# Attention with routed experts: statistics of two batches moved into the ramp, roots by Newton steps on GpSimd, and counts over tiles summed by TensorE

### What does this kernel compute?

```python
x = L0_attn_x                                  # (4, 512, 256)
xn = _layernorm(x, axis=-1)                    # (x - mean) / sqrt(var + 1e-5)
# attention
q = (xn @ wq).reshape(B, T, H, Dh)
c_kv = xn @ w_down                             # latents, 128 wide
k, v = split((c_kv @ w_up).reshape(B, T, H, 2 * Dh))
q, k = _apply_rope(q, 0), _apply_rope(k, 0)
attn = softmax(causal(einsum('bqhd,bkhd->bhqk', q, k) * scale))
attention = einsum('bhqk,bkhd->bqhd', attn, v).reshape(B, T, H * Dh) @ wo
# experts
scores = sigmoid(xt @ gate_w.T)                # 2048 tokens x 8 experts
top_scores, top_idx = top_k(scores, 2)
top_scores = 2.5 * top_scores / (sum(top_scores) + 1e-20)
routed = sum over the two picks of top_score * expert(xt)
shared = silu(xt @ sw1) * (xt @ sw3) @ sw2
return x + attention + routed + shared
```

### Which lines change?

- Ahead of the steps VectorE works out the statistics of batches 0 and 1 alone, each with a root by ScalarE, then normalises batch 1, then takes the statistics of batch 2. Those of batch 3 follow inside step -4. For batches 2 and 3 the inverse root is a guess from the bits by VectorE and three Newton steps on GpSimd. Batch 2 is normalised in the middle of step -3.
- In step -4 the latents of batch 0 come ahead of the first query projection, on TensorE and on ScalarE. ScalarE runs one Tanh on zeros ahead of the steps. The shared expert's weights are split in two halves with a wait for each, one ahead of the latent rows and one behind them.
- TensorE adds up the counts: 16 matmuls with ones, each shifted by one tile more, accumulate into the bank of the ranks, in place of one matmul of counts. The scan on VectorE falls away.
- The low parts of three half experts, those of steps 0 to 2, are made by GpSimd; before, VectorE made them at the head of steps 1 to 3.
- The split of the second pair's attention weights moves from step 2 to step 1.

```diff
+        def projections(s):
+            q, r = prep(s)
+            return 1 if s == 1 else q if r == 2 and q > 1 else None
...
+        BY_POOL = tuple(n for s in range(PICK_AT, PLACE_AT + 1) for n in part_steps(s))
...
 # TensorE
-                pe.matmul(rank_bank[:, 0:TT * E], before[:, :], chosen[:, :], start=True, stop=True)
-                pe.matmul(rank_bank[:, TT * E:2 * TT * E], ones[:, :], chosen[:, :], start=True,
-                          stop=True).then_inc(rank_ok, 1)
+                pe.matmul(rank_bank[:, 0:TT * E], before[:, :], chosen[:, :], start=True, stop=False, skip_group_check=True)
+                for d in range(1, TT + 1):
+                    last = pe.matmul(rank_bank[:, d * E:TT * E + E], ones[:, :], chosen[:, 0:(TT + 1 - d) * E],
+                                     start=False, stop=d == TT, skip_group_check=True)
+                last.then_inc(rank_ok, 1)
...
+                if s == -LEAD:
+                    pe.wait_ge(wd_lo_ok, 2)
+                    latent(0, latent_bank)
                 project(s + 4, 0)
                 if s == -LEAD:
-                    batch_latents(s - 1)
+                    latent_rows(0)
...
 # ScalarE
+            std_of(1)
             ac.wait_ge(ld_a, 16)
             ac.activation(wa_hi[:, 0, :], raw_a[:, 0:WUV], ACT.Copy).then_inc(wa_hi_ok, 1)
             m_parts(1, 0, f_bank[:, :])
-            std_of(1, slice(NT, TT))
+            ac.wait_ge(zero_ok, 2)
+            ac.activation(std[:, 2 * NT:TT], g[:, 0:2 * NT], ACT.Tanh)
...
+                if s == -LEAD:
+                    latent(b1, latent_bank)
                 swap(s + 4, 0)
                 if s == -LEAD:
-                    shared_parts()
-                    batch_latents(b1)
+                    shared_parts(0)
+                    latent_rows(b1)
+                    shared_parts(1)
...
 # GpSimd
+            def inverse_std():
+                v, r, m = (rstd[:, k, 2 * NT:TT] for k in range(3))
+                pool.wait_ge(guess_ok, 1)
+                for n in range(3):
+                    step(pool.tensor_tensor(m, r, r, ALU.mult))
+                    step(pool.tensor_tensor(m, m, v, ALU.mult))
+                    step(pool.tensor_scalar(m, m, -0.5, 1.5, ALU.mult, ALU.add))
+                    pool.tensor_tensor(v if n == 2 else r, m, r, ALU.mult).then_inc(newton_ok, 1)
+                    pool.wait_ge(newton_ok, n + 1)
+            def expert_parts(n):
+                pool.wait_ge(part_hi_ok, n + 1)
+                c = PART[n % 2]
+                pool.tensor_tensor(raw_f[:, c].bitcast(F32R), raw_f[:, c], f32(split[:, 0:c.stop - c.start]),
+                                   ALU.subtract).then_inc(pool_lo_ok, 1)
...
                 sin_product(s + 3, 1)
+                if s == 1 - LEAD:
+                    pool.wait_ge(xn_ok, 3 * NT)
...
                 if s == -LEAD:
                     shared_parts()
-                if r == 2:
-                    weights_low(q)
+                    inverse_std()
+                for n in part_steps(s):
+                    if n in BY_POOL:
+                        expert_parts(n)
+                if projections(s):
+                    weights_low(projections(s))
...
 # VectorE
+            def guess_std():
+                t = slice(2 * NT, TT)
+                v, r = (rstd[:, k, t] for k in range(2))
+                ve.wait_ge(inv_step, B)
+                step(ve.tensor_scalar(v, mv[:, t, 1], EPS, None, ALU.add))
+                ve.tensor_scalar(r.bitcast(I32), v.bitcast(I32), -0.5, 1597463007.0, ALU.mult, ALU.add).then_inc(guess_ok, 1)
...
             variance(1)
+            guarded(1)
             for k in range(KD):
                 x_low(0, k, s_bank[k])
+            m_parts(1, 0, f_bank[:, :])
+            inverse_std(1)
+            normalised(1)
             variance(2)
-            variance(3)
-            guarded(1, slice(NT, TT), B)
-            m_parts(1, 0, f_bank[:, :])
-            inverse_std(1, slice(NT, TT))
-            normalised(1)
...
-            def place_counts():
-                ve.wait_ge(rcopy_ok, 1)
-                step(ve.tensor_copy(scan[:, 0, TT + 1:2 * TT, :], count[:, 0:TT - 1, :]))
-                for n, d in enumerate((1, 2, 4, 8)):
-                    step(ve.tensor_tensor(scan[:, (n + 1) % 2, TT:2 * TT, :], scan[:, n % 2, TT:2 * TT, :],
-                                          scan[:, n % 2, TT - d:2 * TT - d, :], ALU.add))
             def place_tiles():
-                step(ve.tensor_tensor(best_e[:, 0:E], scan[:, 0, 2 * TT - 1, :], count[:, TT - 1, :], ALU.add))
-                ve.tensor_tensor(score[:, :, :], scan[:, 0, TT:2 * TT, :], rank, ALU.add)
-                step(ve.tensor_tensor(work[:, :, :], best_e[:, 0:E].unsqueeze(1).to_broadcast(all_t),
+                ve.wait_ge(rcopy_ok, 1)
+                step(ve.tensor_tensor(work[:, :, :], count.unsqueeze(1).to_broadcast(all_t),
                                       flat(steps_r[:, :, :]).unsqueeze(2).to_broadcast(all_t), ALU.is_gt))
...
             def expert_parts(n):
+                if n in BY_POOL:
+                    return
                 ve.wait_ge(part_hi_ok, n + 1)
...
+                if s == 1 - LEAD:
+                    ve.wait_ge(newton_ok, 3)
+                    normalised(2)
                 row_max(s + 2, 2)
...
                 if s == -LEAD:
                     batch_latents(b1)
+                    variance(3)
+                    guess_std()
...
                     x_low(b, 0, u_bank)
                     x_low(b, 1, pt_bank)
-                    if b + 1 < B:
-                        normalised(b + 1)
+                    if b == 2:
+                        normalised(3)
```

More of the change, by code:

```diff
@@ L168, in moe_attention_kernel @@
         ld_table, ld_a = sem("ld_table"), sem("ld_a")
+        ld_up = sem("ld_up")
         ld_raw, st_part = sem("ld_raw"), [sem(f"st_part{n}") for n in range(3)]
@@ L176, in moe_attention_kernel @@
         stats, var_ok, std_ok = sem("stats"), sem("var_ok"), sem("std_ok")
-        inv_step = sem("inv_step")
+        inv_step, guess_ok, newton_ok, pool_step = sem("inv_step"), sem("guess_ok"), sem("newton_ok"), sem("pool_step")
         xn_ok, xt_ok, xhi_ok, xlo_ok = sem("xn_ok"), sem("xt_ok"), sem("xhi_ok"), sem("xlo_ok")
@@ L189, in moe_attention_kernel @@
         m_ok, m_hi_ok, m_lo_ok = sem("m_ok"), sem("m_hi_ok"), sem("m_lo_ok")
+        pool_lo_ok = sem("pool_lo_ok")
         part_hi_ok, part_lo_ok = sem("part_hi_ok"), sem("part_lo_ok")
@@ L208, in moe_attention_kernel @@
         wd_r = probs[:, 1, 0:D].rearrange("p (k n) -> p k n", k=KD)
-        scan = xs[:, :, :].rearrange("p a d -> p (a d)")[:, 0:2 * 2 * TT * E].rearrange("p (a t e) -> p a t e", a=2, e=E)
         route_m = ysb[:, :, :].rearrange("p a d -> p (a d)")
         score, work = (route_m[:, n * TT * E:(n + 1) * TT * E].rearrange("p (t e) -> p t e", t=TT) for n in (2, 3))
-        ranks_of = route_m[:, 0:2 * TT * E]
+        ranks_of = route_m[:, 0:TT * E + E]
         latent_bank = rank_bank = out_bank[0][:, :, :].rearrange("p n d -> p (n d)")
@@ L257, in moe_attention_kernel @@
         for e in (E, *range(E)):
-            RAW_DMAS.append(RAW_DMAS[-1] + 2 * len(cuts(e * HID, HID, 2 * P)))
+            RAW_DMAS.append(RAW_DMAS[-1] + (2 * len(cuts(e * HID, HID, 2 * P)) if e < E else 0))
             RAW_DMAS.append(RAW_DMAS[-1] + sum(n * len(cuts(e * HID + a, m, P)) for n, a, m in ((1, 0, P), (2, P, REST))))
@@ L312, in expert_up @@
                         sp.dma_start(up[:, :, w, a - e * HID:z - e * HID],
-                                     src[:, :, at:at + z - a]).then_inc(ld_raw, 16)
+                                     src[:, :, at:at + z - a]).then_inc(ld_raw if e < E else ld_up, 16)
             def expert_down(e):
@@ L363, in expert_step @@
                     sp.dma_start(to[:, 0, c], f32(split[:, 0:c.stop - c.start])).then_inc(st_part[0], 16)
-                    sp.wait_ge(part_lo_ok, n)
+                    by_pool = sum(m < n for m in BY_POOL)
+                    if n - 1 in BY_POOL:
+                        sp.wait_ge(pool_lo_ok, by_pool)
+                    else:
+                        sp.wait_ge(part_lo_ok, n - by_pool)
                     sp.dma_start(to[:, 1, c], raw_f[:, c]).then_inc(st_part[(n - 1) % 2 + 1], 16)
@@ L367, in expert_step @@
                     if n == 0:
-                        sp.wait_ge(sh_hi_ok, 1)
-                        sp.wait_ge(sh_lo_ok, 1)
+                        sp.wait_ge(sh_hi_ok, 2)
+                        sp.wait_ge(sh_lo_ok, 2)
                     if n >= 2:
@@ L648, in expert_output @@
                 pe.wait_ge(glo_ok, f + 1)
+                if f == 0:
+                    pe.wait_ge(sh_hi_ok, 2)
+                    pe.wait_ge(sh_lo_ok, 2)
                 if t is not None:
@@ L675, in batch_latents @@
                     return
-                if b == 0:
-                    pe.wait_ge(wd_lo_ok, 2)
-                need(pe, ctlo_ok, b)
```

(73 more changed lines are left out.)

### What did one profiled run look like?

How to read it: one execution, slowest core, us unless ns; L and a number is a source line. 1 busy time by engine, 2 the same in 40 slices (tenths; PEclk the granted TensorE clock), 3 DMA queues, 4 the chain that set the end, 5 groups by cost and what they waited for, 6 DMA issues and landing times.

```text
span 734.9 us, 15636 instructions
## 1 busy us (share of the span) xinstructions
PE 696.6 (95%) x4515; PEld 625.8 (85%) x4515; DVE 631.9 (86%) x1763; ACT 604.5 (82%) x1511; POOL 542.9 (74%) x498
## 2 busy tenths in 40 slices
PE   4788979999999999999999999999999999999985
PEld 3777867988888999999999999999999999988875
DVE  6577889999998888889888988898889888888885
ACT  3666757888878999899989899988998899988872
POOL 2544547788777788878888878877897888886890
PEclk9999999999999999999999999999999999999999
DMA  9543522444334364656456554755566555512103
GB/s 298 173 159 110 190 82 89 130 156 144 110 104 157 120 167 120 182 155 157 121 141 205 134 154 128 205 135 149 135 164 172 149 136 129 149 12 62 59 4 111
DMA packets 65507, 100.28 MB, mean 136 GB/s; under 512 B 9648, under 2 KB 38928, under 8 KB 65424
## 3 DMA queue, kind: packets, MB, share of 16 engines
q1 hardware_dynamic: 58272, 89.96, 39.7%
q0 software_dynamic: 7152, 9.34, 7.7%
HBM read 70.50 MB, written 28.78 MB: 135 GB/s over the span
## 4 chain that ended last, share of the span: by engine, by line
PE 71%; DVE 13%; ACT 5%; issue 5%; POOL 4%; DMA 1%; DVEq 0%; ACTq 0%; POOLq 0%
PE qk_proj L457 14%; PE u_acc L457 13%; PE scores L457 13%; PE out_acc L457 10%; PE ffn L457 9%; PE probs_t L560 7%; DVE acc L1283 2%; POOL swapped L938 2%; POOL rot L946 2%; DVE rot L1228 2%; ACT swapped L780 2%; DVE rot L1235 2%; DVE pt_lo L1259 1%; PE ffn L641 1%; PE ffn L615 1%
## 5 line engine op out<-in xcount | busy, mean ns | idle before, releaser
L938 POOL TENSOR_TENSOR swapped<-swapped,sin_t 128x512 f32<-128x512 f32 x128 | 167.5, 1309 | 132.2 <-DVE rot L1235 105.3
L953 POOL TENSOR_TENSOR qk_lo<-rot,qk_hi 128x512 fp32r<-128x512 f32 x128 | 164.3, 1294 | 11.3 <-ACT qk_hi L789 9.2
L1259 DVE TENSOR_TENSOR pt_lo<-probs_t,pt_hi 128x512 fp32r<-128x512 f32 x238 | 117.6, 494 | 49.4 <-ACT pt_hi L811 48.7
L800 ACT ACTIVATE probs<-scores,nbias 128x512 f32<-128x512 f32 (+3 forms) x256 | 135.1, 528 | 28.3 <-DVE nbias L1244 26.9
L780 ACT ACTIVATE swapped<-qk_proj 64x512 f32<-64x512 f32 x256 | 151.9, 593 | 6.3 <-PE qk_proj L457 1.6
L811 ACT ACTIVATE pt_hi<-probs_t 128x512 fp32r<-128x512 f32 x238 | 105.0, 441 | 32.7 <-PE probs_t L560 21.5
L1244 DVE CUSTOM_DVE_ANT_0 scores<-scores,mask 128x512 f32<-128x512 f32 (+3 forms) x256 | 125.3, 489 | 3.7 <-PE scores L457 1.6
L1283 DVE SCALAR_TENSOR_TENSOR acc<-out_acc,rsum,acc 128x256 f32<-128x256 f32 x256 | 111.1, 476 | 3.8 <-PE out_acc L457 2.0
L560 PE MATMUL probs_t<-ident,probs 128*128 128x128 f32 x604 | 106.1, 275 | 6.7 <-DVE pt_lo L1259 6.5
L1228 DVE TENSOR_TENSOR rot<-qk_proj,cos_t 128x512 f32<-128x512 f32 x128 | 87.5, 683 | 10.0 <-ACT swapped L780 9.1
L560 PEld LDWEIGHTS probs_t<-ident,probs 128*128 128x128 f32 x604 | 75.6, 140 | 22.9 <-issue 6.9
(11 more groups left out here) (189 smaller groups left out, 1918.6 us busy)
## 6 DMA issues: line engine op xcount, KB each, us to landing
wt<-expert_parts SPq DMA_DIRECT2D x39, 704.0 KB, 4.4
wt<-expert_parts SPq DMA_DIRECT2D x39, 512.0 KB, 3.9
raw_a<-in_attn SPq DMA_DIRECT2D x8, 768.0 KB, 5.3
xs_sorted<-u_lo SPq DMA_DIRECT2D x3, 1677.0 KB, 8.0
xs<-xs_sorted SPq DMA_DIRECT2D x39, 129.0 KB, 2.5
expert_parts<-split SPq DMA_DIRECT2D x8, 352.0 KB, 2.2
expert_parts<-raw_f SPq DMA_DIRECT2D x8, 352.0 KB, 2.4
ys_tokens<-mask SPq DMA_DIRECT2D x1, 2176.0 KB, 7.5
```

The lines of the kernel that those rows point to most:

```text
L800: ac.activation(probs[:, m % 2, PR_AT[i]:PR_AT[i] + n], s_bank[i % 2][:, 0:n], ACT.Exp, bias=nbias[:, m % 2, i:i + 1], scale=-1.0, accum_o ...
L938: pool.tensor_tensor(swapped[:, which, :], swapped[:, which, :], sin_t[:, :], ALU.mult).then_inc(sinm_ok[which], 1)
L953: pool.tensor_tensor(qk_lo[:, m % 2, which, :], rot[:, which, :], f32(qk_hi[:, m % 2, which, :]), ALU.subtract).then_inc(rlo_ok[which], 1)
L1259: ve.tensor_tensor(pt_lo[:, c], turn_bank(m, j)[:, 0:n], f32(pt_hi[:, c]), ALU.subtract).then_inc(ptlo_ok, 1)
```

### How fast was the old version?

| | before |
|---|---|
| median of 3 runs | 737.48 us |
| profiled execution, its own time | 736.77 us |
| profiled execution, span | 734.9 us |
| TensorE busy | 696.6 us (95%) |
| VectorE busy | 631.9 us (86%) |
| ScalarE busy | 604.5 us (82%) |
| GpSimd busy | 542.9 us (74%) |
| granted TensorE clock, mean | 0.995 of full speed |

### Faster or slower?

The kernel now needs 0.58% less time.

The changed kernel takes 731.2 us (median of 8 runs, 730.8 to 734.6). The kernel before, run beside it on the same chip, takes 736.5 us (8 runs). The ratio is 0.9942, with a 95% interval from 0.9927 to 0.9956: 4.3 us faster by the ratio, 3.2 to 5.4 us by its interval. The two medians lie further apart, 5.3 us, because the changed kernel's eight runs fall in two clusters, five from 730.8 to 731.3 us and three from 733.4 to 734.6 us; their mean is 732.1 us. What follows goes by the ratio. The forecast was 732.2 us.

What follows compares the result with a forecast made beforehand. TensorE was taken as nearly always busy from about 120 us, with other engines setting the pace only in ramp and routing, VectorE in the latter. 737.5 - 2.2 (ramp) - 3.1 (routing) = 732.2 us, range 729.0 to 735.8 us.

Steps and rivals of the forecast that it cites:

- The latents ahead of the query projection: In the ramp: TensorE's first place needs only VectorE's low parts, ready by about 12.9 us, not GpSimd's weight split; gains about 1.4 us.
- The table load: In the ramp: ScalarE's table load of 1.28 us, ahead of the first Tanh, moves into idle time; 1.3 us more.
- The Newton steps: In the ramp: GpSimd's twelve small steps end near 28 us; if late, they hold up rotations and normalising in step -3.
- The ramp's whole term: Up to the routing: 2.2 us counted as saved, from TensorE's earlier start and ScalarE's table load, against some added VectorE work.
- The routing: VectorE sets the end; scan (2.0 us) and three low parts (2.5 us) fall away; of 4.5 us, 3.1 us is counted.
- The block of step 2: VectorE's routing block, before TensorE's transposes at 95.64 us: the scan from 91.71 to 93.68 us falls away (2.0 us).
- The low part in step 3: One of three low parts of 0.6 to 1.1 us that VectorE loses in the routing, 2.5 us in all.
- GpSimd's extra work: Extra subtractions in the routing, near 1.4 us each, may delay a rotation; with late Newton steps the kernel takes 739 us.
- The sixteen matmuls: In the routing: sixteen short matmuls cost TensorE about 1 us, in a step in which it has idle time.

### Why was the prediction right, and which of its terms were off?

**The main cause.** The change is faster because it shortens two stretches in which TensorE waits for other engines: the ramp (up to about 60 us) and the routing (about 60 to 120 us). TensorE's wait for ScalarE and VectorE behind the first latents (3.1 us, with a table load of 1.28 us in it) fell to 1.7 us or less, its wait for GpSimd's weight split (1.7 us) went, and its longest wait behind the routing block of VectorE went from 2.6 to 1.4 us. From 120 to 700 us TensorE is busy for 576.4 of 580 us, and little is lost again: the lead, which is how far the changed kernel's trace is ahead at the same instruction, was 4.5 us at 110 us and still 4.3 us at the last head, at 720 us. The prediction reasoned so, and forecast 732.2 us; measured were 731.2 us, a ratio of 0.9942. As a saving it forecast 5.3 us (2.2 in the ramp, 3.1 in the routing), and 4.3 us came (3.2 to 5.4 us). By the medians it is 5.3 us as well (736.5 and 731.2 us), but that agreement rests on five of the eight runs, as the other three lie 2 to 4 us higher. Both terms that make up the 5.3 us had errors, told below. Neither part does it alone. With the ramp part alone the kernel was 1.5 us faster than before (0.8 to 2.3 us), with the routing part alone 1.8 us (0.6 to 2.9 us), with both 4.3 us (3.2 to 5.4 us).

**The latents ahead of the query projection.** The prediction said that with the latents in the first place TensorE would no longer wait for GpSimd's split of the weights, and so gain 1.4 us. The wait did go: TensorE's first long product started 1.27 us earlier. But only 0.5 us of it were left 12 matmuls later, when the latent rows started at 18.09 us against 18.57 us. This term was mis-sized, 0.5 us against 1.4 us. In both executions matmuls of 512 columns started 0.43 us apart at first and 0.23 us apart later, and the slow pace ended near the same time, 17.0 us before and 17.5 us after, wherever the work stood. 512 columns in 0.43 us are those of 1.2 GHz; the profile's column of the granted clock shows 1.00 there, so the pace has to be read from the matmuls. The earlier start bought matmuls at half pace.

**How much that pace varies.** In three executions of kernels with this ramp (the scan put back, the low parts put back, one Newton step) the same twelve matmuls ran at the full pace from the first one, in 3.3 us in place of 5.1 us. Their first heads came 1 to 2 us earlier. The changed kernel's eight runs lie in two clusters, five from 730.8 to 731.3 us and three from 733.4 to 734.6 us; the profiled one, with the slow start, is of the upper. Of the three quick ones, two were the fastest run of their kernel (of twelve and of six). With the ramp alone and with the weights' split put back the traced execution started slow and lay above its kernel's median. That the start explains the clusters is likely, but was not shown, since only one execution of each kernel has a trace. The Trainium skill, on the page "TensorE: Matmul & The Clock Gate" (Part 1: The HAM clock gate), says that the same kernel can begin with different numbers of slow matmuls from one run to the next; this ramp, seen with 5.1 us and with 3.3 us, agrees.

**The table load.** The prediction counted 1.3 us for moving ScalarE's table load into idle time. The load now ran at 13.13 us, ahead of the steps. The first Tanh that the routing needs followed ScalarE's copy directly at 21.42 us, and the low parts of batch 0's latent rows ended at 22.36 us against 24.25 us. Of these 1.9 us, 0.5 us are TensorE's earlier start, and of the rest, 1.4 us, the table load is 1.28 us. This step was right. It also took away something that the prediction did not mention: before, TensorE had no work from 22 to 24 us and half the clock from 23.9 to about 27 us, and in the changed kernel's trace it kept the full clock there. What that is worth can't be told from the next wait.

**The Newton steps.** The inverse roots of batches 2 and 3 come from twelve small steps on GpSimd. The prediction put their end near 28 us, about when batch 2 is wanted, and charged nothing for it by name. They ended at 28.3 us, and VectorE had waited for them for 0.87 us. Then it normalised four tiles in 2.44 us where 1.38 us is usual, beside GpSimd's product with the sines, which had waited too and started at 28.41 us, and GpSimd's next sum waited for VectorE until 30.89 us. The chain of waits runs through all of this, and between the end of batch 0's latents (22.36 us) and the rotation at 34.77 us the lead fell from 1.9 to 1.3 us. With one Newton step in place of three, the wait was gone and the four tiles took 1.38 us. That kernel measured 0.9915 of the one before. But the stretch from batch 0's latents to the first head was no shorter there (36.8 against 36.0 us, with half the clock from 20 to 26.6 us), and its four runs lie where the five faster runs of the changed kernel lie. So what the Newton steps cost the whole kernel stays open. The ramp's whole term was 2.2 us in the prediction and 1.3 us in the trace, 1.5 us with the ramp alone; it was too large, yet inside that run's interval.

**The routing.** The prediction said that VectorE sets the end there, took 4.5 us off its blocks, and counted 3.1 us. In the traces the lead grew by 3.3 us between the first and the fifth head, and the kernel with all of the routing part undone was 2.7 us slower than the changed one by the ratios. Putting the scan alone back cost 3.0 us, putting the low parts alone back 1.1 us, so the scan is the larger item. Undoing single parts adds up to more than undoing all; the scan put back by itself meets GpSimd's weight split, which undoing all moves away (1.83 us for an addition of 0.30 us). A difference of two such ratios is also uncertain by more than 1 us. In pieces, from the two traces: step 1 gained 0.7 us from the low part that left VectorE and lost 0.55 us again, the most of it because ScalarE now splits the second pair's weights there (0.86 us at 82.36 us). From the reciprocal of the third head's softmax sums to the next rotation of a key it took 3.36 us, with that split back in step 2 2.93 us, and before the change 2.81 us. The block of step 2 gave 1.3 us of the 2.8 us that were taken out of it. The low part in step 3 gave its full 1.1 us, and 0.7 us came from the clock, which the prediction did not count. That 3.1 us came so near the trace's 3.3 us is in part luck: the prediction took 1.4 us off for delays that it did not size, the delays came elsewhere, and the clock gave some of them back.

**What ate half of step 2.** In that block a sum of 16 elements took 1.27 us in place of 0.18 us while GpSimd subtracted a weight tile from 89.85 to 91.75 us, and a comparison of 128 elements took 0.67 us in place of 0.28 us while GpSimd made a low part from 88.18 to 89.90 us. Together they are the 1.5 us that are missing (2.8 less 1.3 us). The prediction expected GpSimd's extra work to delay rotations; it delayed VectorE itself, by 1.1 us through the split that moved and by 0.4 us through the new low part. With the split back in its old step that sum took 0.19 us, and another tiny sum one step later took 1.73 us. With the low parts back on VectorE the comparison took 0.28 us. The Trainium skill, on the page "SBUF — State Buffer" (Who interferes with whom), says that a VectorE instruction with two inputs from SBUF can't run beside a GpSimd instruction that reads SBUF, and that the one that starts first keeps the other out until it is done; the sum ended with GpSimd's instruction in the changed kernel (91.77 and 91.75 us) and with the split in its old step (103.42 and 103.39 us), which agrees. So does a case in which VectorE was not held: two updates of `acc`, whose other input is in PSUM, took 0.88 us beside GpSimd's low part (88.59 us) and 0.88 us before the change with GpSimd idle.

**What gave back some.** The prediction missed a gain. Before the change, TensorE had 1.0 us of work between 92 and 95 us, and then was granted 0.57 of its clock on average from 95 to 99 us. In the changed kernel's trace it kept the full clock. Between the low parts of transposes behind VectorE's block (95.21 and 92.48 us) and the next rotation of a key (103.18 and 99.77 us) the code is the same, and the lead grew from 2.73 to 3.41 us: 0.7 us. It isn't sure to happen: with the routing part alone, whose VectorE block is the same, the clock fell to half from 97 to 100.4 us all the same and a query projection took 2.56 us in place of 1.4 us; with the scan put back TensorE had no work for 3 us and the clock fell too.

**The sixteen matmuls.** Expected to cost 1 us in idle time, they took 0.70 us of TensorE's time, and no wait behind them shows in the chain.

### What carries over to other kernels?

A block of small VectorE operations that stands between a busy TensorE and its next work is worth shortening even by tenths of a microsecond each, and a running sum over tiles can be had from TensorE for a fraction of the time (0.7 us for sixteen matmuls in place of 2.0 us of copies and adds). Work moved to GpSimd isn't free for VectorE: lay the long GpSimd instruction where VectorE reads PSUM (two such operations took 0.88 us with and without it) or is idle, since here a 0.2 us operation on two SBUF inputs that met it lasted until it ended (1.27 and 1.73 us). And for a gain of half a per cent look at several executions: a trace of one may hold a slow start of TensorE or a fall of its clock worth 1 to 2 us, and another execution of the same code may not have it.

### What did the hardware show that was not expected?

- TensorE's first twelve matmuls of 512 columns took 5.1 us in one execution and 3.3 us in another of the same ramp, and the earlier start of the work did not move the end of the slow pace (17.0 and 17.5 us). With the routing part alone they began 0.23 us apart, at 14.2 us, and were 0.43 us apart from 15.4 us on. There the profile's granted clock showed it (0.50 from 16 to 18 us); in the kernel before and in the changed one it read 1.00 over matmuls that were 0.43 us apart.
- Two executions with the same VectorE block gave TensorE the same work in the 3 us up to its end (1.60 us from 90 to 93 us, and 1.61 us from 91.71 to 94.71 us). It kept the full clock behind it in one and had half the clock from 97 to 100.4 us in the other.
- A VectorE sum of 8 or 16 elements, 0.18 us by itself, took 1.25, 1.27 and 1.73 us beside one GpSimd subtraction of 768 elements, and a comparison of 128 elements, 0.28 us by itself, 0.67 us beside one of 704.
